# Key copies on ScalarE, new instruction lists, and unread TensorE products in a delta-rule block

## What was changed

ScalarE does the copy of the transposed keys right behind its squares and frees the bank; VectorE's step R is gone. The lists of TensorE, ScalarE, VectorE, GpSimd and the DMA queue are new, and so is the map of banks. In the first pass VectorE does the step `last.0` just ahead of `last.1`, behind the key convolutions. TensorE does products that nobody reads ahead of the steps Ba, Bb, Bc of chunks 2 to 7, O and Y in the last head, and at four places of the second norm.

```diff
-        "Bc.6@3 D.11@1 D.12@1 D.13@1 conv.q.1@0 D.14@1 conv.q.2@0 D.15@1 last.0@0 conv.q.3@0 Ba.7@3 Bc.0@2 "
...
-        "conv.v1.3@1 Ba.2@2 conv.v0.2@1 Bc.7@3 S@0 Bc.2@2 R.0@0 R.1@0 Ba.3@2 conv.v0.3@1 M.1.0@1 X.1.1@1 Bc.3@2 "
...
+        "last.0@0 D.11@1 Bc.6@3 D.12@1 D.13@1 Ba.7@3 D.14@1 conv.q.1@0 D.15@1 Bc.0@2 conv.q.2@0 conv.k.1@0 Ba.1@2 "
+        "conv.k.2@0 conv.v1.1@1 conv.k.3@0 conv.q.3@0 last.1@0 conv.v0.1@1 Bc.1@2 Y@4 Ba.2@2 conv.v1.2@1 X.1.0@1 "
+        "conv.v0.2@1 Bc.2@2 S@0 conv.v0.3@1 Ba.3@2 X.1.1@1 conv.v1.3@1 Bc.3@2 M.1.0@1 Ba.4@2 cols@0 Bc.7@3 KK.0@0 "
...
-LATER = {}
+LATER = {("last", 0): ("last", 1)}
...
+WARM = {(HQK - 1, (s, c)): 1 for s in ("Ba", "Bb", "Bc") for c in range(2, NCH)}
+WARM.update({(HQK - 1, ("O",)): 8, (HQK - 1, ("Y",)): 2})
+WARM_NORM = {"residual": 4, "squares": 5, "diagonal": 4, "scaled": 4}
...
+        def keep_warm(count, bank, moving):
+            for _ in range(count):
+                nc.tensor.matmul(bank, ident, moving, start=True, stop=True)
...
                 def step(n, s):
                     kind = s[0]
+                    keep_warm(WARM.get((n, s), 0), ta[:, 0:OWN], hT[:, 0, 0:OWN])
...
-                        ps, _ = content(n, s)
+                        ps, done = content(n, s)
                         evicted(act, n - 1, ("S",))
+                        all_of(act, s_sfull, 7, n - 3)
...
                         last.then_inc(s_ksum, 1)
+                        nc.scalar.activation(ktok[n % 3][:, 4 * s[1]:4 * s[1] + 4, :].rearrange("p c d -> p (c d)"),
+                                             ps[:], ACT.Copy).then_inc(done, 1)
...
-                    elif kind == "R":
-
-                        ps, done = content(n, s)
-                        all_of(dve, s_sfull, 7, n - 3)
-                        dve.wait_ge(s_ksum, 2 * n + s[1] + 1)
-                        v.tensor_copy(ktok[n % 3][:, 4 * s[1]:4 * s[1] + 4, :].rearrange("p c d -> p (c d)"),
-                                      ps[:]).then_inc(done, 1)
...
+                def warm(at):
+                    keep_warm(WARM_NORM[at], psB[:, 3, 0:OWN], hT[:, 0, SEQ - OWN:])
+
+                warm("residual")
+                ln_pe(pe, s_ln2, OWN, 1, means, x3, xsq, diag, psA, psB, lambda n: pe.wait_ge(s_x1, KT), warm=warm)
+                warm("scaled")
```

More of the change, by code:

```diff
@@ L77 @@
     "pe":
[4 rows of a table removed]
[4 rows of a table added]
     "act":
[4 rows of a table removed]
[4 rows of a table added]
     "dve":
[6 rows of a table removed]
[5 rows of a table added]
     "pool":
-        "KK.2@2 lower.0@3 lower.1@3 zero.1@2 KK.3@2 zero.0@2 diff.0@1 diff.1@1 X.1.0@2 S@1 X.1.1@2 Bc.6@4 KK.0@1 "
-        "KK.1@1 Bc.7@4",
+        "KK.0@1 KK.1@1 Bc.7@4 KK.2@1 KK.3@1 lower.1@2 lower.0@2 zero.1@1 diff.0@0 zero.0@1 diff.1@0 X.1.0@1 S@0 "
+        "X.1.1@1 Bc.6@3",
     "sp":
-        "N.3@2 NB@2 rows.0@1 rows.1@1 T.0@2 TL.0@2 T.1@2 TL.1@2 wz@3 weights@0 N.1@1 N.0@1 wo@4 N.2@1",
+        "N.3@2 NB@2 rows.0@1 rows.1@1 T.0@2 wz@4 T.1@2 TL.0@2 TL.1@2 weights@0 N.1@1 wo@4 N.0@1 N.2@1",
 }
 BANK_OF = (
-    "P.k.0:0 P.k.1:2 P.q.0:1 P.v0.0:0 P.v0.1:2 P.v1.0:2 P.v1.1:1 S:2 R.0:1 R.1:0 V.0:0 V.1:1 V.2:2 V.3:0 "
-    "KK.0:1 KK.1:2 KK.2:0 KK.3:2 X.1.0:0 X.1.1:1 X.2.0:1 X.2.1:0 X.3.0:2 X.3.1:1 Z:2 O:0 Y:1"
+    "P.k.0:0 P.k.1:2 P.q.0:1 P.v0.0:0 P.v0.1:2 P.v1.0:0 P.v1.1:1 S:1 R.0:2 R.1:2 V.0:1 V.1:0 V.2:0 V.3:0 "
+    "KK.0:1 KK.1:2 KK.2:0 KK.3:2 X.1.0:0 X.1.1:1 X.2.0:1 X.2.1:1 X.3.0:2 X.3.1:2 Z:0 O:0 Y:1"
 )
-LATER = {}
+LATER = {("last", 0): ("last", 1)}
 def key(word):
@@ L184, in layernorm_sems, with ln_pe @@
                     ("mean", "xc", "sq", "var", "ve", "sd", "newton", "diag", "wide", "xn", "h")}
-        def ln_pe(pe, s, blk, nblk, mean_w, src, xc_sq, diag, ps_mean, ps_var, ready, products=None):
+        def keep_warm(count, bank, moving):
+            for _ in range(count):
+                nc.tensor.matmul(bank, ident, moving, start=True, stop=True)
+        def ln_pe(pe, s, blk, nblk, mean_w, src, xc_sq, diag, ps_mean, ps_var, ready, products=None,
+                  warm=lambda at: None):
             for n in range(nblk):
@@ L192, in ln_pe @@
                 mm.then_inc(s["mean"], 1)
+            warm("squares")
             for n in range(nblk):
@@ L201, in ln_pe @@
                 products()
+            warm("diagonal")
             for n in range(nblk):
@@ L1543, in _ @@
                 mm = nc.tensor.matmul
-                ln_pe(pe, s_ln2, OWN, 1, means, x3, xsq, diag, psA, psB, lambda n: pe.wait_ge(s_x1, KT))
+                def warm(at):
[3 more added lines that the diff above has]
+                warm("scaled")
                 pe.wait_ge(s_gate, 16)
```

## What the kernel has to compute

```python
h = layernorm(x) * (1 + ca) + sa
q, k, v = silu(causal_conv4(h @ W_qkv))            # per head, 1024 rows, 128 columns
q, k = rmsnorm(q), rmsnorm(k)
g = cumsum(-exp(A_log) * softplus(a + dt_bias))    # inside a chunk
M = tril(beta * k @ k.T * exp(g_i - g_j), -1);  T = inv(I + M)
for chunk in chunks:                                # state: 128 x 128
    v_new = T @ (beta * v) - (T @ (beta * k * exp(g))) @ state
    out   = (q * exp(g)) @ state + (q @ k.T * decay) @ v_new
    state = state * exp(g_last) + (k * exp(g_last - g)).T @ v_new
x = x + ga * (rmsnorm(out) * norm_w * silu(z)) @ W_out
h = layernorm(x) * (1 + cb) + sb                    # the second norm
x = x + gb * (experts(h) + shared(h))
```

## The kernel as it stood

| what | value |
|---|---|
| median of 3 runs | 1002.74 us (1002.62 to 1071.06) |
| the profiled execution, its span | 1000.26 us, 998.7 us (core 6) |
| spans of the other cores | 982.5 to 993.3 us |
| busy in the whole span: PE, DVE, ACT, POOL | 849.0, 780.6, 698.3, 483.6 us |
| busy from 200 to 250 us: PE, DVE, ACT, POOL | 45.44, 46.06, 42.74, 29.04 us |
| granted TensorE clock, 200 to 250, 900 to 925, 925 to 950 us | 1.00, 0.68, 0.59 |
| PE busy, 900 to 925 and 925 to 950 us | 17.58, 11.29 us |

### Profiler output for the unedited kernel

One profiled execution on the slowest core, in us unless ns is written; L12 is line 12 of the kernel. 1 busy time (PEld: TensorE's weight loads), 2 busy tenths in 40 slices (PEclk: granted clock), 3 DMA queues, 4 the chain that ended last, 5 costly groups with the idle time before them and its releaser, 6 DMA issues. The chain is left out here.

```text
span 998.7 us, 30251 instructions; the slowest of 8 cores (982.5 to 998.7 us)
## 1 busy us (share of the span) xinstructions
PE 849.0 (85%) x9168; PEld 655.4 (66%) x9168; DVE 780.6 (78%) x1867; ACT 698.3 (70%) x1722; POOL 483.6 (48%) x434
## 2 busy tenths in 40 slices
PE   6827488989898989898989898989898989777498
PEld 3714466767777667777777777677777776654276
DVE  2445988898989988989999989879989898732231
ACT  2324677797979787978797979777979796642131
POOL 5024655555555555555555656555656563210021
PEclk8556697999999999999999999999999999996699
DMA  6013333342434243434243434233434232100510
GB/s 173 1 48 90 48 93 70 78 89 68 90 68 89 67 88 69 91 68 88 68 80 79 89 69 89 68 70 86 80 78 91 68 68 29 33 23 6 174 63 11
DMA packets 229728, 72.29 MB, mean 72 GB/s; under 512 B 174889, under 2 KB 216873, under 8 KB 229572
## 3 DMA queue, kind: packets, MB, share of 16 engines
q1 hardware_dynamic: 229572, 70.36, 31.2%
HBM read 48.96 MB, written 21.36 MB: 70 GB/s over the span
## 5 line engine op out<-in xcount | busy, mean ns | idle before, releaser
L703 PE MATMUL pp<-hT,wq 128*128 128x512 f32 (+1 forms) x448 | 197.6, 578 | 2.2 <-DVE gb L1219 2.2
L1409 POOL TENSOR_TENSOR gb<-gb,columns 128x1024 f32<-128x1024 f32 x32 | 73.8, 2306 | 155.9 <-DVE last_sum L1179 155.9
L1171 DVE SCALAR_TENSOR_TENSOR vT<-raw_v,cw,vT 128x1024 f32<-128x1024 f32 x96 | 132.1, 1377 | 2.3 <-ACT vT L937 2.1
L703 PEld LDWEIGHTS pp<-hT,wq 128*128 128x128 f32 x448 | 86.1, 196 | 72.0 <-issue 67.5
L761 PE MATMUL pp<-T,N 128*128 128x64 f16 x2304 | 84.9, 194 | 32.0 <-DMA T<-block_inverses 24.2
L761 PEld LDWEIGHTS pp<-T,N 128*128 128x128 f16 x2304 | 78.9, 99 | 37.2 <-issue 36.6
L1420 POOL TENSOR_TENSOR N<-gb,N 128x512 f16<-128x512 f32 x64 | 74.5, 1166 | 47.9 <-ACT N L989 46.9
L1052 ACT ACTIVATE yl<-bk,slc 128x128 f32<-128x128 f32 x224 | 70.8, 374 | 35.8 <-PE bk L834 35.8
L795 PE MATMUL tb<-T_transposed,XI 128*128 128x64 f16 x2304 | 93.8, 193 | 1.1 <-ACT TT L1029 0.8
L814 PE MATMUL bk<-S,kT 128*128 128x256 f32 x224 | 73.8, 412 | 14.0 <-DVE S L1290 11.4
L843 PE MATMUL bk<-yl,ktok 128*128 128x256 f32 x224 | 74.7, 416 | 12.0 <-ACT yl L1052 11.1
(11 more groups left out here) (229 smaller groups left out, 2116.9 us busy)
## 6 DMA issues: line engine op xcount, KB each, us to landing
gb<-gate_rows SPq DMA_DIRECT2D x32, 512.0 KB, 4.8
n_rows<-gb SPq DMA_DIRECT2D x64, 256.0 KB, 2.8
wq<-in_wqkv SPq DMA_DIRECT2D x16, 512.0 KB, 3.3
block_inverses<-WH SPq DMA_DIRECT2D x32, 128.0 KB, 2.0
wz<-in_wz SPq DMA_DIRECT2D x16, 256.0 KB, 3.5
wo<-in_wo SPq DMA_DIRECT2D x16, 256.0 KB, 3.5
NB<-n_rows SPq DMA_DIRECT2D x16, 128.0 KB, 3.2
T<-block_inverses SPq DMA_DIRECT2D x128, 16.0 KB, 3.0
```

The costliest lines, as they stand in the source:

```text
L703: last = mm(ps[:, 0:at.stop - at.start], wq[n % 2][:, kt, co:co + HD], hT[:, kt, at], start=(kt == 0), stop=(kt == KT - 1))
L1171: v.scalar_tensor_tensor(x, raw[t][:, k:k + x.shape[1]], w, x, ALU.mult, ALU.add).then_inc(s_conv[t], 1)
L1409: g_.tensor_tensor(gb[:, us, :], gb[:, us, :], columns[:, 0, n, us].unsqueeze(2).to_broadcast([P, GU, P]), ALU.subtract).then_inc(s_sub, 1)
```

## A guess before measuring

The prediction took VectorE to set the pace in the middle heads. From 1002.7 us it subtracted 12 for the heads, 9 for the end and 3 for the first head, giving about 979 us, range 966 to 994.

## Timing with the edit

Run time went up by 3.3%.

The changed kernel is slower: 1035.28 us against 1002.98 us, median of four runs each, ratio 1.033 with a 95% interval of 1.026 to 1.040. The forecast was 979 us, with a range of 966 to 994. All eight cores are longer (1017.8 to 1035.3 us against 982.5 to 998.7 us). Some executions of any kernel here are slower because one die shows a lower granted clock, as one of the four of the kernel before did with 1071.06 us; all ratios leave these out.

What follows compares the result with a forecast made beforehand.

Steps and rivals of the forecast that it cites:

- VectorE sets the pace, so its two copies of 0.68 us are worth 1.2 us a head: Mid-kernel heads: VectorE, busy 46.1 us in 50, sets the pace; losing its two key copies saves about 1.2 us per head.
- ScalarE stands at 44 of 50, so it takes the copies: Mid-kernel heads: ScalarE copies in 0.60 us each, gains 1.2 us of work and stays below the other engines.
- TensorE keeps its work, and I count 12 us: Some 14 full heads: a head falls to 48.8 us at best, 17 us in all, counted as 12 for small waits.
- The ends: Last head with second norm: unread products and TensorE's high clock gain 9 us; first head: earlier key convolutions gain 3 us.
- The first head: First head: key convolutions ahead of the broadcast-row wait make keys ready 4.5 us earlier; GpSimd's decay chain limits this to 3 us.
- The other side that was named: Whole kernel: ScalarE's later answers and new order keep the head at 50 us, only ends gain; about 991 us, within 2%, chance 0.35.

## Looking back

### Why the prediction was wrong

The main cause of the measured 1.033 is that the new lists let VectorE's instructions run beside GpSimd's, where they take longer. A head grew from 48.8 to 51.5 us on a core whose TensorE clock stayed high. Moving one GpSimd memset ahead by one place took 1.0 of these 2.7 us away (ratio 1.017), and cutting two more GpSimd steps that stood beside VectorE's took another 1.1 us (ratio 1.011, on another chip). These 2.1 us came out of VectorE's busy time, 47.0 to 45.0 us a head. With that, VectorE's waits were 4.5 us a head where they had been 3.5, and what makes the other 0.7 us is open.

- The step "VectorE sets the pace, so its two copies of 0.68 us are worth 1.2 us a head" failed. It was read from busy shares in one stretch of 50 us: VectorE 46.1, TensorE 45.4. Over ten heads on core 1 TensorE was the busier one, 45.7 against 45.3 us a head. The head of 50 us was the slowest core's; by the median of the cores it was 48.8 us already, the figure that was forecast as the best. With these copies cut to 8 of 512 columns and nothing else changed, the kernel before took 1.0022 times as long (0.9988 to 1.0056). The freed 8.3 us in 400 came back: 5.8 us more of waiting ahead of a step of the state chain, nearly all for TensorE, 1.5 us more for ScalarE, and 2.0 us in the output norm's products, which took longer. So VectorE's copies mostly filled a gap in which its next input was not ready. In the Trainium skill, Perfetto Trace Analysis, section Identifying the Most-Contended Engine, the engine with the highest occupancy is to be optimized first. Here the measurement differs and decides.
- The step "ScalarE stands at 44 of 50, so it takes the copies" hid a risk that the old order shows. With the old lists and the copies on ScalarE, a head took 50.3 us, 1.6 us more than before. In the heads without a fall of TensorE's clock it was 1.0 us more. The two copies stood just ahead of ScalarE's scaling of the state product there, which is the likely reason and was not tested alone. In the new lists the same copies cost nothing: cut to 8 columns, the head stayed at 51.5 us. So the copies are not what made the changed kernel slow.
- The step "TensorE keeps its work, and I count 12 us" took the lists as neutral, with small waits at most. It forecast 12 us of gain in the heads, which lost 49 us. Most of a head's loss was inside instructions, not ahead of them: VectorE's busy time rose by 1.7 us a head although its copies were gone, its waits by 1.1 us. In the changed kernel a 128x256 conversion to float16 on VectorE took 1.65 us where it took 0.29, a scaling of 16 columns 0.57 for 0.17, a 128x512 product of two SBUF tiles 1.57 for 1.09, and the output norm's products 0.62 for 0.35 on average: 3.3 us a head. The forecast took lengths from the rows of before, and GpSimd's place in time, which the new lists moved, was no term of it.
- The first five heads were no term of the sum. By the medians over cores the time from the first inversion to the sixth grew by 21 us (240.0 to 261.4), 8 us more than five heads at 2.7 us. On six of the eight cores the changed kernel's TensorE clock fell to half for 6 to 10 us between 205 and 220 us, on the seventh at 254 and 274 us, on the eighth not between 175 and 350 us; in the kernel before no core showed a fall from 170 to 350 us. On core 1 the head with this fall took 53.6 us where later ones took 51.4. Why the clock fell is open: with the memset moved, and with the two steps cut as well from the fourth head on, all eight cores still showed a fall between 200 and 220 us, and these five heads still took 256.6 and 254.0 us by the medians.
- The ends were forecast with the right mechanisms. The last head and the second norm gained 7.1 us by the medians of the cores where 9 were forecast: with the unread products in its waits TensorE kept its high clock, and the output products took 1.97 us for 3.35. The unread products, put at 0.42 us each, took 0.23 (16 in 3.62 us). With the old lists and the unread products left in, this end took 160.3 us as against 160.8 in the changed kernel and 167.9 before, so it does not need the new lists. The first head gained 3.1 us where 3 were forecast; single cores went from 7.1 us less to 2.9 us more, so that the sizes agree so closely is luck in part. Together 10 us, against some 49 us lost between.
- The other side that was named, ScalarE's later answers and an unchanged head at 991 us, was not the one that came. No term let a head grow.

### What to carry to other kernels

A busy share says who works, not who is waited for: before work is moved off the busiest engine, cut that work to a sliver and look whether the time falls. When lists are reordered, compare the same instruction's mean length before and after. A VectorE row that grew on the same shape is a reason to look for a GpSimd step beside it, and moving that step is a cheap thing to try: one place was worth 1.0 us of a head of 51.5 us here, though two other rows grew by it. Unread products in TensorE's waits at a thin end are worth trying too: here the end got 7.1 us shorter, with the clock at 1.00 on core 1 where it had been at 0.55 and 0.70.

### What the hardware showed

VectorE's busy time contained time in which it was held. A 128x256 step from float32 to float16 took 0.28 to 0.29 us alone and 1.65 us when it began 0.3 us behind the start of a GpSimd memset of 1.80 us, ending 0.15 us behind it. A step of 16 columns took 0.57 instead of 0.17 us beside a GpSimd subtraction, and a 128x128 product of the output norm 1.25 instead of 0.35 us. But the kind matters. In the kernel before (core 1) a product of two tiles in SBUF stood inside the same memset and kept its length:

```profile
485.97 1.80 POOL L1434 MEMSET T<- 128x2048 f32 x1
486.17 1.09 DVE L1141 TENSOR_TENSOR PR<-W,XR 128x512 f32<-128x512 f32 x1
```

while in the changed kernel the same product took 1.57 us beside a GpSimd subtraction:

```profile
503.08 1.90 POOL L1416 TENSOR_TENSOR gb<-gb,columns 128x1024 f32<-128x1024 f32 x1 [1.70 <-DVE last_sum L1193]
504.35 1.57 DVE L1155 TENSOR_TENSOR PR<-W,XR 128x512 f32<-128x512 f32 x1
```

The Trainium skill, SBUF — State Buffer, section Who interferes with whom, has it so: VectorE and GpSimd share one pair of SBUF ports, the one that starts first holds it for its whole instruction, a VectorE instruction with two SBUF inputs meets only a GpSimd instruction that reads SBUF, and a one-input step in a two-port mode meets any. The rows of this case agree: 1.09 us beside a memset, 1.57 us beside a subtraction, and a one-input step held to the memset's end; that this step ran in a two-port mode is not shown by a row.
